# Spare slots of two gathers: one common row, or a row for each lane

### What does this kernel compute?

```python
x = x + gine(layernorm(x), edge_attr, src, dst)
x = x + experts(layernorm(x))                      # top 2 of 16, silu(h1) * h2
# graph attention, for each of two heads of 128 columns:
h = layernorm(x) @ W
e = exp(-leaky_relu((h @ a_l)[src] + (h @ a_r)[dst], 0.2))
h_prime = segment_sum(e[:, None] * h[dst], src)
x = x + elu(h_prime / segment_sum(e, src)[:, None])
x = x + slice_attention(layernorm(x))
```

### What was edited?

An empty slot of attention now holds its lane's own number as the node (lane p reads row p), and an empty slot of the experts' table holds `8 * p + 738`. For the latter, the value that is placed is the node less `NODE_MID` (now 738) less 8 times the slot's lane, and `finish` adds a value for each lane.

```diff
-NODE_MID = N_NODES // 2
+SPARE_STEP = 8
+NODE_MID = (N_NODES - SPARE_STEP * P) // 2
...
-            chain.link(pool.memset(s.out.both[:], 0.0))
+            chain.link(pool.iota(s.out.other, pattern=[[0, PAIR_BLOCKS]], base=0, channel_multiplier=1, allow_small_or_imprecise_dtypes=True))
             chain.link(pool.memset(s.out.lane, -1.0))
...
+        spare_row = sb("spare_row", [P, 1])
...
                 for a in range(TOP):
-                    chain.link(nc.vector.tensor_scalar(node[:, a * TILES:(a + 1) * TILES], m.node[:], -float(NODE_MID), None, ALU.add))
+                    last = nc.vector.tensor_scalar(node[:, a * TILES:(a + 1) * TILES], m.node[:], -float(NODE_MID), None, ALU.add)
+                chain.link(last)
+                chain.link(nc.vector.scalar_tensor_tensor(node[:], pos[:], -float(SPARE_STEP), node[:], ALU.mult, ALU.add))
+                nc.vector.tensor_scalar(spare_row[:], m.lane[:], float(SPARE_STEP), float(NODE_MID), ALU.mult, ALU.add)
...
         def finish(dve, chain, tables):
-            chain.link(nc.vector.tensor_scalar(r.node_of_slot[:], tables[:, 0, 0:MOE_BLOCKS], float(NODE_MID), None, ALU.add))
+
+            chain.link(nc.vector.tensor_scalar(r.node_of_slot[:], tables[:, 0, 0:MOE_BLOCKS], spare_row[:, 0:1], None, ALU.add))
```

### What does the profiler show before the change?

How to read it: one execution, slowest core, us unless ns; L and a number is a source line. 1 busy time by engine, 2 the same in 40 slices (tenths; PEclk the granted TensorE clock), 3 DMA queues, 4 the chain that set the end, 5 groups by cost and what they waited for, 6 DMA issues and landing times. The chain is left out here.

```text
span 2414.9 us, 42024 instructions
## 1 busy us (share of the span) xinstructions
PE 1928.7 (80%) x12228; PEld 1690.2 (70%) x12229; DVE 1371.2 (57%) x4082; ACT 1087.9 (45%) x2042; POOL 1646.7 (68%) x1425
## 2 busy tenths in 40 slices
PE   2989999999999999998573899994446666655698
PEld 1888888888888888887572799984334444443477
DVE  5566677677776666665657111213755555554762
ACT  1555665566656565655220111111256666663222
POOL 1577788888888888888665777775767777773200
PEclk9999999999999999999785899997768788885799
DMA  7776666666666666765712335244233333336001
GB/s 203 197 167 150 138 132 135 128 137 135 138 134 140 131 143 132 141 132 104 181 44 79 101 106 159 64 138 129 82 97 105 105 104 105 104 103 54 1 1 43
DMA packets 164653, 279.21 MB, mean 116 GB/s; under 512 B 36538, under 2 KB 104359, under 8 KB 164079
## 3 DMA queue, kind: packets, MB, share of 16 engines
q0 software_dynamic: 92320, 142.07, 30.1%
q1 hardware_dynamic: 71359, 134.83, 19.3%
q10 hardware_dynamic: 900, 1.50, 0.3%
HBM read 266.10 MB, written 70.37 MB: 139 GB/s over the span
## 5 line engine op out<-in xcount | busy, mean ns | idle before, releaser
L707 POOL DMA_INDIRECT edge_sums<-edge_agg,edge_slot x316 | 522.4, 1653 | 120.4 <-issue 88.7
L693 POOL DMA_INDIRECT edge_nf<-node_table,edge_node_idx x316 | 350.7, 1110 | 152.4 <-issue 92.8
L2028 POOL DMA_INDIRECT att_got<-head_table,att_idx x352 | 337.0, 957 | 112.2 <-issue 86.6
L1046 POOL DMA_INDIRECT slot_table<-by_src_pair,by_src_row_i x320 | 323.3, 1010 | 128.6 <-issue 93.8
L501 PE MATMUL edge_e_ps<-edge_w_high,edge_hid_low 128*128 128x256 f32 x1264 | 369.0, 292 | 36.2 <-DVE edge_pre L906 18.7
L901 DVE TENSOR_TENSOR edge_hid_low<-edge_whole,edge_hid_high 128x512 fp32r<-128x512 f32 x316 | 216.9, 690 | 299.8 <-ACT edge_hid_high L841 299.3
L502 PE MATMUL edge_e_ps<-edge_w_low,edge_hid_high 128*128 128x256 f32 x1264 | 353.6, 280 | 0.0
L503 PE MATMUL edge_e_ps<-edge_w_high,edge_hid_high 128*128 128x256 f32 x1264 | 353.2, 279 | 0.0
L501 PEld LDWEIGHTS edge_e_ps<-edge_w_high,edge_hid_low 128*128 128x128 f32 x1264 | 241.1, 191 | 54.0 <-DVE edge_hid_low L901 32.0
L501 PE MATMUL edge_h_ps<-edge_eat_high,edge_w_low 128*128 128x512 f32 x632 | 251.8, 398 | 24.2 <-DVE edge_eat_low L897 23.4
L855 ACT ACTIVATE edge_agg<-edge_s_ps 128x1024 f32<-128x1024 f32 x79 | 81.1, 1027 | 390.5 <-PE edge_s_ps L781 208.7
(11 more groups left out here) (347 smaller groups left out, 3656.1 us busy)
## 6 DMA issues: line engine op xcount, KB each, us to landing
moe_w<-in_L_ffn_w_dram SPq DMA_DIRECT2D x162, 512.0 KB
edge_ea<-in_edge_attr_dram SPq DMA_DIRECT2D x77, 448.0 KB
edge_dst_row<-dst_rows SPq DMA_DIRECT2D x79, 256.0 KB
routed<-moe_out SPq DMA_DIRECT2D x54, 128.0 KB
att_got<-head_table,att_idx POOLq DMA_INDIRECT x352
edge_sums<-edge_zeros SPq DMA_DIRECT2D x8, 640.0 KB
slot_table<-by_src_pair,by_src_row_i POOLq DMA_INDIRECT x320
edge_nf<-node_table,edge_node_idx POOLq DMA_INDIRECT x316
```

Source lines behind the costliest of these rows:

```text
L693: pool.indirect_dma_start(nf[u][:, j, :], None, m.node_table[:, :], bass.IndirectOffsetOnAxis(ap=node_idx[u][:, j:j + 1], axis=0)).then_in ...
L707: pool.indirect_dma_start(m.sums[k][:, :], bass.IndirectOffsetOnAxis(ap=slot[u][:, j:j + 1], axis=0), agg[u][:, j, :], None, compute_op=AL ...
L1046: pool.indirect_dma_start(m.slot_table[:, :], bass.IndirectOffsetOnAxis(ap=self.row_i[:, c:c + 1], axis=0), self.pair[:, c, :], None).then ...
L2028: pool.indirect_dma_start(got[v][:, j, :], None, m.head_table[:, :], bass.IndirectOffsetOnAxis(ap=idx[v][:, j:j + 1], axis=0)).then_inc(la ...
```

### What were the times without the change?

| | before |
|---|---|
| median time, us | 2420.36 |
| lowest and highest, us | 2414.24, 2421.56 |
| time of the profiled execution, us | 2416.96 |
| its span, us | 2414.9 |
| TensorE (PE) busy | 1928.7 us, 80% |
| GpSimd (POOL) busy | 1646.7 us, 68% |
| VectorE (DVE) busy | 1371.2 us, 57% |
| ScalarE (ACT) busy | 1087.9 us, 45% |
| attention's gathers, L2028 | 352 |
| experts' gathers, L1509 | 54 |

### What was predicted before the run?

GpSimd's issue was taken to set mid attention's pace and to be just as full in the experts' stage, with slow one-row reads on the path at attention's end. 2420.4 - 10.6 - 2.0 = 2407.8, predicted as 2408 us, range 2399 to 2416.

### Faster or slower?

About level: a run takes 0.48% less time than it did.

| | before | after |
|---|---|---|
| median time, us (six runs each, in the runs of the comparison) | 2417.52 | 2403.20 |
| lowest and highest, us | 2412.18, 2421.56 | 2400.42, 2409.25 |
| span of the profiled execution, us | 2414.9 | 2406.6 |
| the experts: first gather to first gather of the combination, us | 1329.7 to 1655.7: 326.0 | 1334.8 to 1659.1: 324.3 |
| attention: first gather to last use of a gathered group, us | 1758.0 to 2215.7: 457.7 | 1760.8 to 2208.1: 447.3 |

The ratio is 0.9952, 95% interval [0.9935, 0.9968]: 14.3 us between the medians, and 8 to 16 us by the interval. The profiled executions differ by 8.3 us only, since the one of after reached the experts 5.1 us later (1334.8 against 1329.7), in stages that the change leaves alone. The attention stage itself is 10.4 us shorter.

What follows compares the result with a forecast made beforehand.

Steps and rivals of the forecast that it cites:

- The sum: Whole kernel: 2420.4 us less 10.6 in attention and 2.0 in the experts' stage, giving 2407.8 us.
- GpSimd's issue sets the pace in mid attention: Mid attention: 48 gathers in 60 us, 1.25 us each, at DMA share 0.37 and 105 GB/s.
- a slower landing is hidden there: Mid attention: gathers that land later cost no time, since GpSimd's issue sets the pace.
- reads of the one row are slow: Attention's last 30 us: the DMA share doubles to 0.79 while only 66 GB/s move.
- with 128 different rows the last group is used 7.8 us after its first issue in place of 18.4: Attention's end: last group of four gathers used 10.6 us sooner, right on the path.
- A full queue as the cause: Attention's end: lag from a full queue, and 128 distinct rows dearer than one open: 2424 us; chance of slower 0.04.
- Some 20 whole blocks at the very end: Attention's gathers: part of 5,056 spare slots, in whole blocks where every lane reads row 0 of `head_table`.
- about half of the 5,056 empty slots in the last parts of the buckets: Attention's gathers: about half the spare slots are the last parts of the 20 buckets.
- 5.8 - 3.8 = 2.0 us can go in the experts' stage: Experts' end: last block transposed 5.8 us after issue, first block 3.8; only 2.0 us can go, GpSimd's pace stays.
- about seven: Experts' gathers: 6,912 slots for 5,000 rows; about seven whole blocks and the experts' ends read row 1250.

### Why was the prediction right, but for one term?

The main cause: the graph attention ends with 26 blocks of slots that have no edge, and all their lanes read one row of the table. When all gathers in flight read one common row, they land at 80 GB/s, a group of four gathers in 6.6 us, while GpSimd issues such a group in 5.05 us (351 issues in 443.1 us). In the middle of the stage GpSimd's issue makes the pace, and a short stretch of such slots is made up again; at the end the lag adds up over seven groups, and about 10 us are left over after the last issue. With the lanes of attention's empty slots on different rows alone, the kernel took 2399.2 us against 2414.9 (ratio 0.9947, interval [0.9926, 0.9968]), and the time from the last issue to the last use fell from 14.6 to 2.8 us.

- The sum: 2407.8 us was forecast from 2420.4, 12.6 less; measured were 14.3 less (ratio 0.9952, interval [0.9935, 0.9968], 8 to 16 us). 2.8 of the 4.6 us between the forecast's 2407.8 and the measured 2403.2 come from the kernel before, whose median was 2417.5 over six runs and not the 2420.4 of the first three. The traces account for 10.4 us in attention; the 4 us between this and the medians' 14.3 lie inside the interval and aren't assigned to anything. That 12.6 and 14.3 are close is in part luck: 2.0 of the 12.6 were forecast for a stage where no such gain was found.
- That GpSimd's issue sets the pace in mid attention, and that a slower landing is hidden there: right. The middle is unchanged, 49 of GpSimd's operations in 60 us and 104 GB/s before and after. A group there with 221 empty slots came 6.2 us after the one before it, and the next three made it up. With every slot on row 0, where nothing could hide it, the kernel took 126 us more.
- That reads of the one row are slow, and that with 128 different rows the last group is used 7.8 us after its first issue in place of 18.4, 10.6 us less: right in mechanism and size. It was used 8.4 us after it with the whole change and 6.6 us after it in the kernel that changes attention alone. From first gather to last use attention took 457.7 us before, 447.3 after, and 445.4 in the kernel that changes attention alone: 10.4 and 12.3 us less. The 1.9 us between these two are the last group of the profiled execution of after, which came 6.9 us behind the one before it and not 5; why is open. A full queue as the cause, the way to a slower kernel, is refuted by the kernel that changes attention alone, and by two kernels that issue the same gathers: with every slot on one row the slow pace runs through the whole stage, and with the slots on two rows it is nowhere.
- Some 20 whole blocks at the very end, and about half of the 5,056 empty slots in the last parts of the buckets: the inputs give 26 blocks with 3,328 slots at the end, and 1,728 slots in the buckets. The forecast didn't need it, as it took the lag from the rows.
- That 5.8 - 3.8 = 2.0 us can go in the experts' stage, as the last block's rows were transposed 5.8 us after their gather was issued and the first block's 3.8 us after it: this term failed. With the experts' slots alone changed, the kernel took 2415.0 us against 2414.9 (ratio 1.0002, interval [0.9987, 1.0017], from 3 us less to 4 us more). The experts' stage was 324.3 and 324.7 us long in two traces with the new table, and 324.4 to 326.0 us (mean 325.1) in six with the old one: 0.6 us between the means, less than the spread. The step that was wrong is the reading of the 5.8 us. They weren't a wait for slow rows: in the trace of the kernel before, TensorE goes from the block in front to the last one without a pause, so the 5.8 us are TensorE's own work, which no faster row shortens; with the new table alone it was 5.0 us, also without a wait. The one wait nearby, 0.65 us for the rows of an empty block three before the last, was 0.84 us with the new table. The 3.8 us weren't a clean measure either: the old table gave 3.6 to 3.8 us and the new one 3.1 and 3.2 us, so there the rows did land sooner. The stage's length didn't follow, since GpSimd's issue sets it (302.8 to 303.4 us from the first gather to the last in all eight traces). By the reference's routing only four of the 54 blocks are wholly empty, not about seven. They lie at the end of the third of three runs that go side by side, so each but the very last is followed by two blocks with rows, and three or four placements of edges, at about 1.27 us each, stand between two gathers. That the DMA engines catch up meanwhile is likely, and was not tried by itself.
- The prediction didn't say whether the reads of one gather are in each other's way or those of several gathers. The first guess, within one gather, was too narrow. With each block's empty slots on one row, but each block on another, the slow end was nearly gone (445.9 us for the stage), though a single group with 221 empty slots still came 1 us late; with the common row 1250 in place of row 0 it was as slow as before (457.0 us); with two rows for all slots, half the lanes on each, it was gone (443.7 us).

On the place of the limit: the page "HBM Reference" of the Trainium skill, section "Specifications (TRN2)", gives an effective bandwidth of about 358 GB/s per core. The 80 GB/s on one row are far from it, so by that page the memory's total bandwidth wasn't the limit. The traces agree in so far as the kernel with all slots on two rows moved 105 GB/s, at 0.39 of the engines' time, where the one with all slots on one row moved 80 GB/s at 1.00. Whether the limit sits in a bank, a channel or on the way there, no run shows.

The page "DMA: Bandwidth & Descriptors", section "SWDGE vs HWDGE vs iDMA", says that descriptors of transfers issued from GpSimd are written by a program that runs on GpSimd. The traces fit that: a gather occupies GpSimd for 0.946 to 0.949 us (medians) whichever rows it reads, one or 128 different ones, and 0.30 us lie between two.

### What carries over to other kernels?

Padding indices that all point to one row aren't free: many gathers in a row that read a single row of about 1 KB land at 80 GB/s, and this shows where nothing else paces the stage, above all when the padding lies together at the end. A cheap spread over rows was enough here: two rows, or one row for each gather, did nearly as well as a row for each lane. Before you do the same in a second place, look whether its padding comes in long runs: in the experts' stage, where each such gather stood between others, the spread gained nothing that could be told from zero. And before you count a late use as a wait for data, look whether its engine was idle in front of it.

### What did the runs show of the hardware?

- One row of 1,032 bytes, read by all gathers, is delivered once in 6.6 us / 512 = 12.9 ns, 80 GB/s over 16 DMA engines, which show as busy for 0.82 to 1.01 of the time meanwhile. A busy DMA share of 1.0 thus doesn't mean that the engines move all they can, since 105 GB/s went at 0.39: some of the busy time must be waiting, on what no run shows.
- It isn't the row or its place in the table: row 0 and row 1250 cost the same (last intervals 6.3 to 7.3 and 6.4 to 6.9 us).
- Two neighbouring rows were enough for 105 GB/s at a share of 0.39, against 0.36 to 0.38 with a row for each lane or with the real edges; a row for each gather gave 0.46 to 0.53. So two rows carry at least 105 GB/s; what they carry at most wasn't measured.
- Stages that a change leaves alone differ between executions by as much as the change is worth: the experts began at 1322.8 to 1337.9 us in eight profiled executions. The length of attention from first gather to last use told apart what single totals didn't: 443.7 to 447.3 us in the four kernels whose empty slots aren't all on one row, 455.8 to 457.7 in the three where they are and the edges are read as they should be.
